# Square-tile joins in a blocked triangular inverse, halved substitution steps, and a new order of the work around them

### What is the reference?

```python
q = l2norm(q); k = l2norm(k)
...
Tm = -jnp.einsum('bhnik,bhnjk->bhnij', k_beta, k) * decay
Tm = jnp.where(strict_lower, Tm, 0.0)
inv = jax.scipy.linalg.solve_triangular(eye - Tm, eye, lower=True, unit_diagonal=True)
u = jnp.einsum('bhnij,bhnjd->bhnid', inv, v_beta)
w = jnp.einsum('bhnij,bhnjd->bhnid', inv, k_beta * jnp.exp(gc)[..., None])
def step(S0, xs):
    attn = jnp.where(lower_incl, jnp.einsum('bhik,bhjk->bhij', q_i, k_i) * dec, 0.0)
    v_new = u_i - jnp.einsum('bhik,bhkd->bhid', w_i, S0)
    out_i = inter + jnp.einsum('bhij,bhjd->bhid', attn, v_new)
    ...
out = x + layernorm(gated_rmsnorm(out, z) @ W_out)
out = out + layernorm(ffn(layernorm(out)))
```

### Which lines change?

- The joins of level 0 take two groups at once and use blocks of 32 x 32, alternating between rows 0 to 63 and 64 to 127 of the array (before, `MY` contracted over all 128 rows with zeros in `Y0`). Those of level 1 use blocks of 64 x 64 in the same way. The padding with zeros in `Y` and part of `X` is gone.
- Evictions: `LM` of level 0 two instead of four, of level 1 over 128 partitions at half the width; `MY` of level 0 four instructions instead of eight, of level 1 eight instead of four. `YX` and `lift` are two instructions each, one for either half of the partitions.
- Of the 31 pivots, those whose product has 100 elements or more (25 of them) are cut into two halves of their rows: two products, then two additions. The next pivot's first product waits only for the first half's addition.
- Order: `LM.1.0` comes ahead of `qT.2`, most of `kq` later, `place.1` and `lift` sooner, the key steps `kU` and `kT` ahead of `proj.Q.0`, the loads of `wo` ahead of those of Q. ScalarE's list changes in the same way and is left out below.

```diff
@@ -35,40 +35,40 @@
 
 ORDERS = {
     "tensor": """
-        ba proj.K.0 gc proj.K.1 proj.K.2 at.0 at.1 gcb.0 gcb.1 at.2 proj.K.3 at.3 gcb.2 proj.K.4 gcb.3 proj.K.5
-        proj.K.6 proj.K.7 kT.0 proj.Q.0 kU.0 gram.0.0 gram.0.1 kT.1 kU.1 proj.Q.1 gram.1.0 gram.1.1 kU.2 kT.2
-        gram.2.0 gram.2.1 kT.3 proj.Q.2 kU.3 gram.3.0 proj.Q.3 gram.3.1 proj.Q.4 eg.0 eg.1 eg.2 proj.Q.5
-        proj.Q.6 proj.Q.7 proj.V.0 proj.V.1 proj.V.2 proj.V.3 qT.0 proj.V.4 proj.V.5 proj.V.6 proj.V.7 qT.1
-        proj.Z.0 proj.Z.1 proj.Z.2 proj.Z.3 LM.0.0 LM.0.1 MY.0.0 MY.0.1 kq.0 vT.0.0 qT.2 vT.0.1 kq.1 LM.1.0
-        LM.1.1 LM.0.2 LM.0.3 MY.1.0 MY.1.1 MY.0.2 MY.0.3 kq.2 vT.1.0 LM.1.2 LM.1.3 vT.1.1 MY.1.2 vT.2.0 ye.0
-        vT.2.1 ye.1 MY.1.3 qT.3 kq.3 total st.0 st.1 kS.0 ye.2 eg.3 kS.1 vT.3.0 vT.3.1 yo.0 yo.1 o.0 o.1 ye.3
-        st.2 st.3 kS.2 kS.3 oT.0 oT.1 yo.2 yo.3 o.2 o.3 out.0 oT.2 out.1 oT.3 out.2 out.3""",
+        ba proj.K.0 gc proj.K.1 proj.K.2 at.0 gcb.0 gcb.1 gcb.2 at.1 proj.K.3 at.2 at.3 proj.K.4 gcb.3 proj.K.5
+        proj.K.6 proj.K.7 kU.0 kT.0 proj.Q.0 proj.Q.1 gram.0.0 kU.1 kT.1 gram.0.1 gram.1.0 gram.1.1 kU.2 kU.3
+        kT.2 proj.Q.2 kT.3 gram.2.0 gram.2.1 gram.3.0 gram.3.1 eg.0 proj.Q.3 proj.Q.4 proj.Q.5 proj.Q.6 proj.Q.7
+        proj.V.0 proj.V.1 proj.V.2 proj.V.3 eg.1 proj.V.4 proj.V.5 proj.V.6 qT.0 qT.1 eg.2 proj.V.7 proj.Z.0
+        proj.Z.1 proj.Z.2 proj.Z.3 LM.0.0 LM.0.1 MY.0.0 MY.0.1 kq.0 kq.1 LM.1.0 qT.2 vT.0.0 LM.1.1 kq.2 LM.1.2
+        vT.0.1 MY.1.0 MY.1.1 LM.1.3 vT.1.0 vT.1.1 MY.1.2 ye.0 MY.1.3 ye.1 vT.2.0 kq.3 qT.3 vT.2.1 st.0 st.1
+        total kS.0 kS.1 ye.2 eg.3 vT.3.0 vT.3.1 yo.0 yo.1 o.0 o.1 ye.3 st.2 st.3 kS.2 kS.3 oT.0 oT.1 yo.2 yo.3
+        o.2 o.3 out.0 oT.2 out.1 oT.3 out.2 out.3""",
     "scalar": """
...
     "vector": """
         xnT gate_ins gates gc proj.K.0 proj.K.1 proj.K.2 proj.K.3 proj.K.4 proj.K.5 proj.K.6 proj.K.7 knorm.0
-        gram.0.0 gram.0.1 knorm.1 gram.1.0 gram.1.1 knorm.2 gram.2.0 gram.2.1 knorm.3 gram.3.0 gram.3.1 pack.3.1
-        pack.3.3 blocks sub.0.62 flip.1 flip.0 proj.V.0 proj.V.1 proj.V.2 YX.0.0 kq.0 kq.1 YX.0.1 proj.V.3
-        proj.V.4 proj.V.5 kq.2 YX.0.2 YX.0.3 proj.V.6 proj.V.7 ye.0 ye.1 kq.3 total kS.0 kS.1 ss.Q.0 ye.2 ss.Q.1
-        below.0 digits.0 fac.0 ye.3 fac.1 ss.Q.2 o.0 o.1 kS.2 kS.3 below.1 digits.1 fac.2 o.2 ss.Q.3 fac.3 o.3
-        below.2 digits.2""",
+        gram.0.0 gram.0.1 knorm.1 gram.1.0 gram.1.1 knorm.2 knorm.3 gram.2.0 gram.2.1 gram.3.0 gram.3.1 pack.3.1
+        pack.3.3 blocks sub.0.31 flip.1 flip.0 proj.V.0 proj.V.1 proj.V.2 proj.V.3 kq.0 YX.0.0 YX.0.1 YX.0.2
+        kq.1 YX.0.3 kq.2 proj.V.4 proj.V.5 proj.V.6 proj.V.7 ye.0 ye.1 ss.Q.0 ss.Q.1 ss.Q.2 kq.3 kS.0 kS.1
+        ss.Q.3 total ye.2 below.0 digits.0 fac.0 ye.3 fac.1 o.0 o.1 kS.2 kS.3 below.1 digits.1 fac.2 o.2 fac.3
+        o.3 below.2 digits.2""",
     "gpsimd": """
-        clear fours rows.0 rows.1 rows.2 rows.3 preset masks.0 masks.1 masks.2 masks.3 consts pad proj.Q.0
-        proj.Q.1 pack.0.0 pack.0.1 pack.0.2 pack.0.3 pack.1.0 pack.1.1 pack.1.2 pack.1.3 pack.2.0 pack.2.1
-        pack.2.2 pack.2.3 pack.3.2 proj.Q.2 proj.Q.3 proj.Q.4 proj.Q.5 proj.Q.6 kroot.0 proj.Q.7 place.0 kp.0
-        lift.0 lift.1 kp.1 kp.2 kroot.1 place.1 kp.3""",
+        clear fours rows.0 rows.1 rows.2 consts rows.3 masks.0 masks.1 masks.2 masks.3 preset proj.Q.0 proj.Q.1
+        pack.0.0 pack.0.1 pack.0.2 pack.0.3 pack.1.0 pack.1.1 pack.1.2 pack.1.3 pack.2.0 pack.2.1 pack.2.2
+        pack.2.3 pack.3.2 proj.Q.2 proj.Q.3 proj.Q.4 proj.Q.5 proj.Q.6 proj.Q.7 lift.0 kp.0 kroot.0 place.0
+        place.1 lift.1 kp.1 kp.2 kroot.1 kp.3""",
     "sync": """
-        small load.K.0 load.K.1 load.K.2 load.K.3 load.Q.0 wo.0 load.Q.1 load.Q.2 wo.1 load.Q.3 load.V.0
+        small load.K.0 load.K.1 load.K.2 load.K.3 wo.0 wo.1 load.Q.0 load.Q.1 load.Q.2 load.Q.3 load.V.0
         load.V.1 load.V.2 load.V.3 load.Z.0 load.Z.1 load.Z.2 load.Z.3 ffn.0 ffn.1 ffn.2 wo.2 wo.3""",
 }
 
@@ -206,9 +206,9 @@
         eg = sb("eg", [P, NG, HG, P])
         M = sb("M", [P, NG, UG, P])
         X = sb("X", [P, NG, UG, P // 2])
-        Y = [sb("Y0", [P, 2, UG, P // 2]), sb("Y1", [P, 2, UG, P // 2])]
+        Y0, Y1 = sb("Y0", [P, NG // 2, 2 * UG, BLK]), sb("Y1", [P, NG, HG, P // 2])
         lb = sb("lb", [P, BLK, BLK])
-        prod = sb("prod", [P, BLK * BLK // 4])
+        prod = sb("prod", [P, 2, BLK * BLK // 4])
         xm = sb("xm", [P, 2, BLK, BLK])
         zs = sb("zs", [P, NG, HG, DH])
         ye, yo, S = (sb(name, [P, 2, HG, DH]) for name in ("ye", "yo", "S"))
@@ -325,6 +325,16 @@
 
         def bank_of(step):
             return work[BANK[WORK.index(step)]]
+
+        def half_of(side):
+
+            return slice(side * P // 2, (side + 1) * P // 2)
+
+        def lift(b, side):
+
+            at, to = slice(BLK * b, BLK * b + BLK), P // 2 * side + BLK * b
+            x_b = X[to:to + BLK].rearrange("p g (h i) c -> p (g h) i c", i=2)
+            return x_b[:, :, side, at], xm[at, 0].rearrange("p (m i) c -> p m i c", i=2)[:, :, side, :]
 
         def raw(s, h):
 
@@ -544,9 +553,10 @@
                     pool.tensor_copy(M[at, :, :, at].rearrange("p g u c -> p (g u) c"), xm[at, 1]).then_inc(placed[g], 1)
                 elif name == "lift":
 
-                    at = slice(BLK * g, BLK * g + BLK)
                     pool.wait_ge(flipped, 2)
-                    pool.tensor_copy(X[at, :, :, at].rearrange("p g u c -> p (g u) c"), xm[at, 0]).then_inc(lifted[g], 1)
+                    for side in range(2):
+                        to, of = lift(g, side)
+                        pool.tensor_copy(to, of).then_inc(lifted[g], 1)
                 elif name == "kroot":
 
                     pool.wait_ge(rs_ready, g + 1)
@@ -635,38 +645,50 @@
 
             def join(step):
                 name, lv, g = step
-                x_g, m_g, y_g, l_g = X[:, g], M[:, g], Y[lv][:, g % 2], Lneg[:, g]
                 low, high = slice(0, P // 2), slice(P // 2, P)
-                if name == "LM" and lv == 0:
-
-                    pe.wait_ge(flipped, 1)
-
-                    right = g % 2
-                    at = slice(2 * BLK * right + BLK, 2 * BLK * right + 2 * BLK)
-                    col = 2 * BLK * right
-                    units = Lneg[:, g - right:g - right + 2].rearrange("p g u t -> p (g u) t")
-                    each(step, lambda i: [(units[at, i, col:col + BLK], xm[at, 1, UG * (g - right) + i, :])], BLK,
-                         2 * UG)
-                elif name == "LM":
+                if lv == 0:
+
+                    pair_units = Lneg[:, 2 * g:2 * g + 2].rearrange("p g u t -> p (g u) t")
+                    if name == "LM":
+                        pe.wait_ge(flipped, 1)
+                    else:
+                        pe.wait_ge(y_made[0], ORDINAL["LM", 0, g])
+                        pe.wait_ge(flipped, 2)
+                    ps = bank(step)
+                    for i in range(2 * UG):
+                        u = 2 * UG * g + i
+                        for right in range(2):
+                            to = slice(2 * BLK * right, 2 * BLK * right + BLK)
+                            dst = ps[to, i * BLK:(i + 1) * BLK]
+                            if name == "LM":
+                                at = slice(2 * BLK * right + BLK, 2 * BLK * (right + 1))
+                                ins = pe.matmul(dst, pair_units[at, i, to], xm[at, 1, u, :], start=True, stop=True)
+                            else:
+                                ins = pe.matmul(dst, xm[to, 0, u, :], Y0[to, g, i, :], start=True, stop=True)
+                    ins.then_inc(work_filled, 1)
+                    return
+                if name == "LM":
 
                     pe.wait_ge(m_cleared, 1)
-                    pe.wait_ge(m_made[0], g + 1)
+                    pe.wait_ge(m_made[0], ORDINAL["MY", 0, g // 2])
                     pe.wait_ge(placed[2], 1)
                     pe.wait_ge(placed[3], 1)
-                    each(step, lambda u: [(l_g[:, u, low], m_g[:, u, high])], P // 2, UG)
-                elif name == "MY" and lv == 0:
-
-                    pe.wait_ge(y_made[0], g - g % 2 + 2)
-                    pe.wait_ge(flipped, 2)
-                    each(step, lambda u: [(xm[:, 0, UG * g + u, :], y_g[:, u, :])], P // 2, UG)
-                elif name == "MY":
-
-                    pe.wait_ge(padded, 2)
-                    pe.wait_ge(y_made[1], g + 1)
+                else:
+
+                    pe.wait_ge(x_preset, 2)
+                    pe.wait_ge(y_made[1], ORDINAL["LM", 1, g])
                     pe.wait_ge(x_made[0], g + 1)
-                    pe.wait_ge(lifted[0], 1)
-                    pe.wait_ge(lifted[1], 1)
-                    each(step, lambda u: [(x_g[:, u, :], y_g[:, u, :])], P // 2, UG)
+                    pe.wait_ge(lifted[0], 2)
+                    pe.wait_ge(lifted[1], 2)
+                ps = bank(step)
+                for u in range(UG):
```

(129 more changed lines are left out.)

### What did one profiled run look like?

One profiled execution on the slowest core, in us unless ns is written; L12 is line 12 of the kernel. 1 busy time (PEld: TensorE's weight loads), 2 busy tenths in 40 slices (PEclk: granted clock), 3 DMA queues, 4 the chain that ended last, 5 costly groups with the idle time before them and its releaser, 6 DMA issues.

```text
span 151.9 us, 3290 instructions; the slowest of 8 cores (150.7 to 151.9 us)
## 1 busy us (share of the span) xinstructions
PE 138.2 (91%) x1092; PEld 121.7 (80%) x1092; DVE 123.4 (81%) x321; ACT 114.8 (76%) x342; POOL 73.6 (48%) x119
## 2 busy tenths in 40 slices
PE   7889998897999999999579999999989999998980
PEld 7779785696898888843179999999989999887970
DVE  0637998899889899999999799998389795797653
ACT  3133899999885569999899999899968755514661
POOL 7733999869986999999940650610030000000000
PEclk9999999999999999999965999999999999999999
DMA  5780842643104445451039850000044000000000
GB/s 112 247 290 12 263 154 70 211 140 94 44 4 138 145 152 167 134 170 69 0 88 321 227 201 0 4 0 0 0 142 140 0 6 0 0 0 0 4 0 35
DMA packets 3888, 14.38 MB, mean 95 GB/s; under 512 B 416, under 2 KB 928, under 8 KB 3488
## 3 DMA queue, kind: packets, MB, share of 16 engines
q1 hardware_dynamic: 3872, 14.17, 29.9%
HBM read 14.04 MB, written 0.13 MB: 93 GB/s over the span
## 4 chain that ended last, share of the span: by engine, by line
PE 52%; DVE 29%; ACT 10%; issue 4%; DMA 2%; DVEq 0%; ACTq 0%
PE work L615 12%; PE pair L615 11%; DVE pair L1124 7%; DVE prod L1120 7%; PE proj L615 6%; PE proj L793 5%; PE proj L581 4%; DVE Lneg L1250 3%; PE work L633 3%; DMA x_sb<-in_x 2%; PE work L822 2%; ACT chan_k L875 2%; PE work L688 2%; ACT Lneg L970 2%; DVE chan_k L349 2%
## 5 line engine op out<-in xcount | busy, mean ns | idle before, releaser
L581 PE MATMUL proj<-yo,w_raw 128*128 128x256 f32 (+1 forms) x192 | 37.8, 347 | 1.5 <-DVE chan_k L349 1.4
L581 PEld LDWEIGHTS proj<-yo,w_raw 128*128 128x128 f32 x192 | 31.4, 190 | 6.1 <-DVE chan_k L349 2.4
L349 DVE SCALAR_TENSOR_TENSOR chan_v<-raw_v,small,chan_v 128x255 f32<-128x255 f32 (+2 forms) x48 | 20.4, 495 | 0.1
L349 DVE SCALAR_TENSOR_TENSOR chan_k<-proj,small,chan_k 128x255 f32<-128x255 f32 (+2 forms) x48 | 19.0, 472 | 1.2 <-ACT chan_k L875 1.1
L444 POOL TENSOR_TENSOR chan_q<-chan_q,shifted 128x256 f32<-128x256 f32 x24 | 17.5, 728 | 1.9
L467 POOL TENSOR_TENSOR chan_q<-chan_q,eg 128x512 f32<-128x512 f32 x4 | 5.6, 1394 | 26.0 <-PE pair L633 12.6
L439 POOL TENSOR_TENSOR shifted<-raw_q,small 128x256 f32<-128x256 f32 x24 | 14.7, 613 | 0.0
L1124 DVE TENSOR_TENSOR pair<-prod,pair 128x31 f32<-128x31 f32 (+15 forms) x31 | 10.7, 346 | 1.1
L1120 DVE TENSOR_TENSOR prod<-lb,pair 128x31 f32<-128x31 f32 (+15 forms) x31 | 10.5, 338 | 1.1
L875 ACT ACTIVATE chan_k<-proj,small 128x256 f32<-128x256 f32 x16 | 6.6, 474 | 3.6 <-PE proj L581 3.6
L581 PE MATMUL proj<-w_raw,yo 128*128 128x512 f32 x16 | 7.6, 605 | 1.2 <-ACT zs L1020 1.1
(11 more groups left out here) (283 smaller groups left out, 391.7 us busy)
## 6 DMA issues: line engine op xcount, KB each, us to landing
w_raw<-in_w_pieces SPq DMA_DIRECT2D x16, 512.0 KB, 4.1
ffn_raw<-in_w_ffn SPq DMA_DIRECT2D x3, 1024.0 KB, 11.2
w_o<-in_w_out SPq DMA_DIRECT2D x4, 512.0 KB, 5.2
x_sb<-in_x SPq DMA_DIRECT2D x1, 256.0 KB, 3.5
small<-in_small SPq DMA_DIRECT2D x1, 144.5 KB, 3.3
out<-x_sb SPq DMA_DIRECT2D x1, 128.0 KB, 2.0
```

What stands on the lines that cost most here:

```text
L349: engine.scalar_tensor_tensor(out=acc, in0=src, scalar=w_conv[:, s, h, TAPS - 1 - back:TAPS - back], in1=acc, op0=ALU.mult, op1=ALU.add).t ...
L581: ins = pe.matmul(ps, a, b, start=(i == 0), stop=(i == len(terms) - 1))
```

### How long did it take before?

| what | value |
|---|---|
| time, median of 3 | 153.84 us (153.5 to 154.14) |
| span of the profiled execution, slowest core | 151.9 us |
| TensorE matmuls busy | 138.2 us, 91% |
| VectorE busy | 123.4 us, 81% |
| ScalarE busy | 114.8 us, 76% |
| GpSimd busy | 73.6 us, 48% |
| chain that ended last | PE 52%, DVE 29%, ACT 10%, issue 4% |
| granted TensorE clock, 77 to 84 us | 0.53 |

### What was predicted before the run?

Up to 76 us VectorE's substitution and TensorE's projections run side by side; behind it TensorE bounds the time, with ScalarE nearly full. 153.8 - 1.2 - 0.5 - 2.5 = 149.6 us, range 146.3 to 152.8.

### Did it help?

New time over old: 1.0384, so slower.

| | before | after |
|---|---|---|
| time, median | 153.78 us (153.5 to 154.14) | 159.69 us (159.04 to 160.56) |
| ratio after to before | | 1.0384 (1.034 to 1.0429) |
| span of the profiled execution | 151.9 us | 157.3 us |
| TensorE busy | 138.2 us | 133.9 us |
| first join starts, all cores | 75.2 to 76.0 us | 77.9 to 78.7 us |

What follows compares the result with a forecast made beforehand.

Steps and rivals of the forecast that it cites:

- Halving the substitution's steps saves about 2 us: VectorE's substitution: 25 pivots are split, each costing 4 x 0.08 us fixed for 2 x 0.20, about -2 us.
- The first join follows 1.2 us sooner: Start of the joins: TensorE's last Z projections come ahead of it; TensorE idled 1.05 us there, taken as -1.2 us.
- Less idling spares the clock, 0.5 us: First MY steps, run while the clock was low: less idling ahead may spare part, -0.5 us.
- Square tiles may run at once, up to half of the joins' time: Joins on TensorE, some 19 us: neighbouring matmuls on other rows and columns, if run together, save up to 9 us.
- 2.5 us of that reach the end: Joins' saving in total time: ScalarE has 1.73 us free in 92 to 113, evictions shrink 1.9 us; taken as -2.5 us.
- Moving the K by Q products back only fills gaps: K by Q products on TensorE: moving them back only fills other gaps; no term in the sum.
- The rival named for the slower side: Substitution and joins: halves keep 0.14 us fixed, +4 us; no join overlap; longer low clock; about 157 us; slower 0.12.

### Why was the prediction wrong?

Forecast were 149.6 us (146.3 to 152.8); 159.69 us were measured, against 153.78 before.

**The main cause** is the new order of the work ahead of the first join. With that part of the order alone put back, on all engines and for the loads, the changed kernel took 153.9 us in the median of ten (ratio to before 0.9985, 0.9945 to 1.0025), so 5.8 of the 5.9 us lost come back; four of the ten executions still took 155.8 to 157.0 us. It works in two stages. The first join starts at 78.7 us for 75.95, because TensorE's Z projections and ScalarE's reading of them come later (the first reading at 75.27 us for 72.27). And from that lateness comes a pause of 2.9 to 5.3 us in the middle of `MY`: TensorE has run through its instructions, and the next 16 KB land only at 86.7 us (slowest core), since 3 MB of feed-forward weights, asked for at 78 us, go first. With two of the three loads held back the pause fell to 2.3 to 3.4 us and the time to 156.99 us; with all three to 0.4 to 0.9 us, though ScalarE then waited up to 4.4 us for its data and the time was 159.09 us. With TensorE's and ScalarE's old lists ahead of the joins, one execution had both cases: the four cores whose first join began at 76.9 to 77.6 us had no pause and spans of 152.1 to 153.3 us, and the two that began last (78.6 us) had 4.0 and 5.4 us of it and spans of 157.7 and 158.5 us.

**Step by step.**

- *Halving the substitution's steps saves about 2 us: right, and too small.* It took 20.3 us for 23.3, 3.0 less. Two halves of 56 columns held VectorE for 0.26 us; less 1.04 ns a column that is 0.07 us fixed for each, for the 0.08 taken.
- *The first join follows 1.2 us sooner: failed.* It came 2.7 us later. The forecast took TensorE's arrival at the joins from the old profile, although the change rewrote every engine's list ahead of them. Making the steps whole again moved the first join of the slowest core by nothing (78.74 us) and the time by 0.7 us, within the spread of the two kernels: the substitution no longer set the start.
- *Less idling spares the clock, 0.5 us: failed.* In 80 to 92 us it was 0.54 for 0.82 on the slowest cores. It fell to half at 80.9 us, behind idle stretches of 1.07 and 0.79 us ahead of the joins and 1.9 us ahead of the pause, and rose at 94.6; on six of the eight cores it fell ahead of the pause. The pause is not all of it: with all loads held back it was 0.72 or more on every core, but with the old order ahead of the joins and no pause it was 0.50 to 0.73, behind a wait of 2.2 us between `LM` and `MY`.
- *Square tiles may run at once, up to half of the joins' time: right.* The first-level `LM` took 2.21 us where two pieces of 2.11 us, 4.22 in all, were its time at the full clock; 16 records of 64 columns took 0.68 for about 1.04. By the Trainium skill (TensorEngine Tiling (Array Packing), Theoretical Speedup) a small dimension of up to 64 gives up to 2 times, one of up to 32 up to 4 times; the trace agrees with these upper ends, with 1.9 for blocks of 32, of which two tiles alternate, and 1.5 for blocks of 64.
- *2.5 us of that reach the end: failed.* With the old order on every engine, square tiles and halved steps together took 154.04 us, ratio 1.0031 (0.9995 to 1.0068). The forecast took the 1.73 us that ScalarE had free in 21, and 1.9 us by which its evictions were to shrink, as room; no row stood behind the 1.9, and in the changed kernel ScalarE's busy time fell by 1.6 us. What the runs showed in its place are two things. With the old order ahead of the joins alone TensorE was busy for only 15.65 of 20 us at 92 to 112 us and ScalarE for 19.22, and TensorE's longest waits all ended with ScalarE. With the old order everywhere the clock behind the joins was 0.76 to 0.95 on the eight cores for 1.00 before. How much each took was not measured.
- *Moving the K by Q products back only fills gaps: failed.* They are later only against the joins: they and the transposes were the slow work between the first-level joins of groups 0 and 1 and those of groups 2 and 3, and now these joins stand in a row, with 128 records in `MY` for 64. So TensorE had issued 570 matmul records by 82.8 us where the old kernel had issued 471, and it was the 570th at which it stood still. The row of short records alone is not enough for the pause: with the old order ahead of it the same row ran through on all eight cores.

The rival named for the slower side (independent halves that cost 0.14 us each, no overlap in the joins) was not what happened; neither of its parts did, and its 4 us on 153.8 make 157.8 us rather than about 157.

**What stays open:** which lists carry the late start. ScalarE's old list alone gave 163.99 us, TensorE's and ScalarE's together 159.47; VectorE's, GpSimd's and the loads were only tried together with them. The new order with the old tiles was not run, so how much of the pause needs the doubled records of `MY` is not shown. And the shares of the low clock and of ScalarE in the square tiles' missing gain were not settled.
